# Routing of the common experts pair by pair in the main loop, and a threshold found two bits a round

## The edit

- The common experts' routing moves into the pair loop. VectorE gets `route` (the chosen expert of 128 tokens) and `place_rows` (the row number in DRAM), and TensorE a tenth attention step (k = 9) of two small bf16 matmuls that count the tokens of each expert. `tally` carries the counts from pair to pair.
- The softmax weights are computed by GpSimd (`weights`, with powers in place of the exponential), which then scatters the 128 rows of that pair at once.
- Each expert has a fixed region of 32 tiles in `xc_dram`. A list, `tile_row`, made by `common_tiles` when the last count is there, tells where each common tile lies, and the load of a tile reads its row number from it. SyncE clears one tile of each region in each turn of the loop.
- The second weights of the common experts are loaded when the last pair's first layer is done, those of the unique ones later in the finish; before, all were loaded after the last logits.
- The threshold takes 14 rounds of two bits with three candidates each. None runs ahead of the first tile; they run in the first five steps of two tiles.
- The places of several other small steps in `EXTRA` change.

```diff
+REGION = PAIRS
+COMMON_ROWS = (NE * REGION + 2) * P
...
 EXTRA = {0: {"early": "a4", "late": "c-2 c-1"},
-         1: {"mid": "n-0 c0 c1", "late": "n-1"},
-         2: {"early": "z", "half": "n-2", "even": "y c2 a5", "last": "c3"},
-         3: {"first": "s c4 a6", "last": "c5"},
+         1: {"mid": "n-0 n-1 c0 c1"},
+         2: {"early": "z n-2", "half": "y c2", "late": "a5", "last": "c3 c4 s a6"},
+         3: {"late": "c5"},
          4: {"last": "x6"},
-         5: {"early": "c6 c7 n00", "half": "n01 a7", "late": "a8"},
-         6: {"early": "n02", "even": "c8 a0 b c9 w c10"},
-         7: {"half": "x0", "last": "c11 c12"},
-         8: {"half": "a1", "mid": "n10 n11 n12 c13 a2"},
-         9: {"late": "a3 c14 c15"},
-         10: {}}
+         5: {"early": "c6 n00 c7 n01 a7", "even": "a8", "mid": "r", "last": "c8"},
+         6: {"early": "n02 a9 c9 q", "mid": "a0 b w c10"},
+         7: {"mid": "x0", "late": "c11"},
+         8: {"half": "a1", "mid": "n10 n11 c12 c13 a2", "late": "n12"},
+         9: {"late": "a3", "last": "c14"},
+         10: {"first": "c15"}}
...
...
+        if k in (8, 9):
+            out.append((ROUTING[k - 8], (n, k)))
...
-    todo = [(0, 8)] + [(1, k) for k in range(ATT)]
+    todo = [(0, 8), (0, 9)] + [(1, k) for k in range(ATT)]
...
+            def clear(part, row, tiles, n):
+                sp.dma_start(part[bass.ds(row, tiles * P), :].rearrange("(a p) n -> p a n", p=P),
+                             zrow[:, ROW - n:ROW].unsqueeze(1).to_broadcast([P, tiles, n])).then_inc(cleared, 16)
...
+            def clear_turn(i):
+                for e in range(NE):
+                    clear(xc_dram, i * P + e * REGION * P, 1, ROW)
+            clear_turn(0)
             with sp.Fori(0, PAIRS - 1) as i:
                 sp.wait_ge(xn_ready, i + 1)
                 load_pair(i + 1)
-            sp.wait_ge(logits_done, 1)
+                sp.wait_ge(cleared, i * (16 * NE) + 16 * (UNIQUE // 2 + 1 + NE))
+                clear_turn(i + 1)
+            def load_down(e):
...
+            sp.wait_ge(y_ready, (PAIRS - 1) * NS + AT[1, 7] + 1)
+            for e in range(NE):
+                load_down(e)
+            sp.wait_ge(y_ready, (PAIRS - 1) * NS + max(k for k in range(NS, NS + NLAST) if slot_of(k) == (4, 0)) + 1)
...
+            for e in range(NE, 2 * NE):
+                load_down(e)
...
             def load_tile(t, k, kind):
-                source, n = ((xc_dram[bass.ds(t * P, P), :], ROW) if kind == "common"
-                             else (xu_dram[bass.ds((t - COMMON) * P, P), :], XROW))
+                if kind == "common":
+                    row = sp.value_load(tile_row[0:1, bass.ds(t, 1)], min_val=0, max_val=COMMON_ROWS - P)
+                    source, n = xc_dram[bass.ds(row, P), :], ROW
+                else:
+                    source, n = xu_dram[bass.ds((t - COMMON) * P, P), :], XROW
...
-            sp.wait_ge(placed, 1)
+            sp.wait_ge(listed, 1)
...
+            def then(ins):
+                steps[0] += 1
+                ins.then_inc(pool_seq, 1)
+                pool_e.wait_ge(pool_seq, steps[0])
+            def weights(n):
+                j = n - DEPTH
+                by_kind = [a.rearrange("p (u e) -> p u e", u=2) for a in (lg[:], power[:])]
+                pool_e.wait_ge(dve_seq, n * ATT_LINKS + LINK0 + (LINKS_AT[8] + 2))
+                then(nc.gpsimd.tensor_tensor(by_kind[1], by_kind[0], best[:].unsqueeze(2).to_broadcast([P, 2, NE]),
+                                             ALU.subtract))
+                then(nc.gpsimd.tensor_tensor(power[:], euler, power[:], ALU.pow))
+                then(nc.gpsimd.tensor_tensor(half_sum[:], by_kind[1][:, :, 0:2], by_kind[1][:, :, 2:4], ALU.add))
+                then(nc.gpsimd.tensor_tensor(prob[:, 0, :], half_sum[:, :, 0], half_sum[:, :, 1], ALU.add))
+                then(nc.gpsimd.tensor_tensor(prob[:, 1, :], prob[:, 0, :], minus[:, 0:2], ALU.pow))
+                then(nc.gpsimd.tensor_tensor(prob[:, 2, :], prob[:, 1, :], minus[:, 0:2], ALU.pow))
+                pool_e.wait_ge(att_sb, n * ATT + 8 + 2)
+                if j >= 0:
+                    nc.gpsimd.tensor_tensor(rows[:, place(j), ROW - 1:ROW], prob[:, 2, 0:1], prob[:, 1, 0:1], ALU.mult)
+                    nc.gpsimd.tensor_tensor(wm[:, j:j + 1], prob[:, 2, 1:2], prob[:, 1, 1:2], ALU.mult)
+                    nc.gpsimd.tensor_tensor(value[:, :, j], hot[:, 0:NE], prob[:, 1, 0:1].to_broadcast([P, NE]), ALU.mult)
+                    last = nc.gpsimd.tensor_tensor(picked[:, :, j], hot[:, NE:2 * NE], valid_sb[:].to_broadcast([P, NE]),
+                                                   ALU.mult)
+                else:
+                    last = nc.gpsimd.tensor_tensor(half_sum[:, :, 0], prob[:, 2, :], prob[:, 1, :], ALU.mult)
+                last.then_inc(weighted, 1)
+                if j >= 0:
+                    pool_e.wait_ge(weighted, n + 2)
+                    pool_e.wait_ge(dest_ready, n + 1)
+                    pool_e.wait_ge(cleared, 16 * (UNIQUE // 2 + 1 + NE * (j + 1)))
+                    nc.gpsimd.indirect_dma_start(xc_dram, offset(ap=dest_c[:, n:n + 1], axis=0), rows[:, place(j), :], None,
+                                                 bounds_check=COMMON_ROWS - 1, oob_is_err=False).then_inc(scattered[0], 16)
...
+            for i in range(PAIRS):
+                if i:
                     token_rstd(i - 1, 6)
                 token_rstd(i, 0)
...
+                if i:
+                    weights(i - 1)
...
...
+                elif what == "att" and k[1] == 9:
+                    weights(PAIRS - 1 + k[0])
...
-            pool_e.wait_ge(placed, 1)
-            for j in range(PAIRS):
-                scatter(0, j)
...
+                elif k == 8:
+                    dve.wait_ge(weighted, i + 1)
+                    link(nc.vector.tensor_tensor(lg[:], ps_a[:, 0:2 * NE], br_sb[:], ALU.add), base)
+                    return
                 else:
-                    last = nc.vector.tensor_tensor(lg_flat[:, bass.ds(i * 2 * NE, 2 * NE)],
-                                                   ps_a[:, 0:2 * NE], br_sb[:], ALU.add)
+                    link(nc.vector.tensor_tensor(spot[:], ps_a[:, 0:NE], tally[:], ALU.add), base)
+                    last = nc.vector.scalar_tensor_tensor(tally[:], ps_a[:, NE:2 * NE], live[:, bass.ds(i, 1)], tally[:],
+                                                          ALU.mult, ALU.add)
                 last.then_inc(att_sb, 1)
+            def route(i):
+                links[0] = LINK0 + LINKS_AT[8] + 1
+                base = i * ATT_LINKS
+                lg_by, order_by, hot_by = [a[:].rearrange("p (u e) -> p u e", u=2) for a in (lg, order_of, hot)]
+                link(nc.vector.tensor_reduce(best[:], lg_by, AX_X, ALU.max), base)
+                link(nc.vector.tensor_tensor(order_by, lg_by, best[:].unsqueeze(2).to_broadcast([P, 2, NE]),
+                                             ALU.is_equal), base)
+                link(nc.vector.tensor_tensor(order_of[:], order_of[:], prior, ALU.mult), base)
+                link(nc.vector.tensor_reduce(first[:], order_by, AX_X, ALU.max), base)
+                nc.vector.tensor_tensor(hot_by, order_by, first[:].unsqueeze(2).to_broadcast([P, 2, NE]),
+                                        ALU.is_equal).then_inc(att_sb, 1)
+            def place_rows(i):
+                links[0] = LINK0 + LINKS_AT[9] + 1
+                base = i * ATT_LINKS
+                link(nc.vector.tensor_tensor(spot[:], spot[:], hot[:, 0:NE], ALU.mult), base)
+                link(nc.vector.tensor_reduce(spot_sum[:], spot[:], AX_X, ALU.add), base)
+                nc.vector.tensor_scalar(dest_c[:, bass.ds(i, 1)], spot_sum[:], padding, None, ALU.add).then_inc(dest_ready, 1)
...
-            logit = [lg[:, DEPTH:DEPTH + PAIRS, NE * u:NE * (u + 1)] for u in range(2)]
-            for u in range(2):
-                then(nc.vector.tensor_reduce(row(3 + u), logit[u], AX_X, ALU.max))
-                then(nc.vector.tensor_tensor(mat(1 + u), logit[u].rearrange("p j e -> p e j"), rep(row(3 + u)), ALU.subtract))
-                then(nc.vector.tensor_scalar(rt[:, 5 + u, :], rt[:, 1 + u, :], 0.0, None, ALU.is_equal))
-            nc.vector.memset(spare(), 0.0).then_inc(shifted, 1)
-            dve.wait_ge(exp_done, 1)
-            for u in range(2):
-                then(nc.vector.tensor_reduce(row(3 + u), mat(1 + u).rearrange("p e j -> p j e"), AX_X, ALU.add))
...
+            def common_tiles():
+                then(nc.vector.tensor_tensor(cnt[:, 6, :], tally[:], start_of, ALU.subtract))
+                expert_tiles()
+                tile_experts(0)
+                then(nc.vector.tensor_scalar(cnt[:, 5, :], cnt[:, 7, :], -1.0, float(REGION), ALU.mult, ALU.add))
+                at_t, before_t = later[:, 0, 0:COMMON], iota_sb[:, 0:COMMON]
+                for e in range(1, NE):
```

(147 more changed lines are left out.)

135 lines of the change are left out of this document (63 added, 72 removed).

## The computation

```python
h = tok(x)                                   # seven convolutions with layernorm and gelu, projection to 192
h = h + attn(layernorm(h))                   # linear attention without softmax, 12 heads, 62 tokens a signal
h = h + ffn(layernorm(h))

def ffn(h):                                  # h: 3968 tokens x 192; 4 common and 4 unique experts, 192 -> 768 -> 192
    pc = softmax(h @ Wsc + bsc); pmax_c = max(pc); route_c = argmax(pc)
    dropped = rank of the token by falling pmax_c within its expert >= capacity      # capacity = 992
    common = expert_mix(h, route_c, W1c, b1c, W2c, b2c) * (pmax_c / pmax_c)
    pu = softmax(h @ Wsu + bsu); route_u = argmax(pu)
    unique = expert_mix(h, route_u, W1u, b1u, W2u, b2u) * (pmax_u / pmax_u)
    return common + dropped * unique
```

## The kernel as it stood

| | us |
|---|---|
| median of 3 runs | 2598.72 |
| lowest, highest | 2597.36, 2600.11 |
| profiled execution, its own time | 2598.76 |
| span of the profile | 2596.6 |
| TensorE matmul busy | 2326.0 (90%) |
| VectorE busy | 1700.6 (65%) |
| ScalarE busy | 1438.7 (55%) |
| GpSimd busy | 209.9 (8%) |

### One profiled run, no edit

One profiled execution on the slowest core, in us unless ns is written; L12 is line 12 of the kernel. 1 busy time (PEld: TensorE's weight loads), 2 busy tenths in 40 slices (PEclk: granted clock), 3 DMA queues, 4 the chain that ended last, 5 costly groups with the idle time before them and its releaser, 6 DMA issues. The chain is left out here.

```text
span 2596.6 us, 54982 instructions
## 1 busy us (share of the span) xinstructions
PE 2326.0 (90%) x16042; PEld 1311.9 (51%) x16043; DVE 1700.6 (65%) x4271; ACT 1438.7 (55%) x2685; POOL 209.9 (8%) x243
## 2 busy tenths in 40 slices
PE   3999999999999999999999999999999865188998
PEld 1444444444444444444444444444444433188898
DVE  2677777777777777777777777777777644445222
ACT  1566666666666666666666666666666421033444
POOL 2000000000000000000000000000000000412644
PEclk8999999999999999999999999999999975599999
DMA  7000000000000000000000000000000000555764
GB/s 203 6 6 5 5 5 5 5 5 5 5 5 5 5 6 7 7 5 5 5 5 5 5 5 5 5 5 5 5 5 0 1 1 22 187 149 168 241 199 131
DMA packets 72551, 94.32 MB, mean 36 GB/s; under 512 B 30697, under 2 KB 61002, under 8 KB 72384
## 3 DMA queue, kind: packets, MB, share of 16 engines
q1 hardware_dynamic: 64608, 78.63, 10.8%
q0 software_dynamic: 7904, 15.20, 1.6%
HBM read 71.85 MB, written 25.10 MB: 37 GB/s over the span
## 5 line engine op out<-in xcount | busy, mean ns | idle before, releaser
L1370 PE MATMUL ps_y<-pool 128*128 128x500 f32 x1816 | 908.8, 603 | 7.5 <-DVE pool L990 5.4
L777 ACT ACTIVATE pool<-pool,aff_sb 128x500 f32<-128x500 f32 (+2 forms) x557 | 429.0, 770 | 259.5 <-DVE pool L1011 258.4
L767 ACT ACTIVATE pool<-pool 128x500 f32<-128x500 f32 (+2 forms) x592 | 338.6, 572 | 339.1 <-DVE pool L998 247.8
L1011 DVE TENSOR_TENSOR pool<-pool,ps_r 128x500 f32<-128x500 f32 (+2 forms) x592 | 359.8, 608 | 170.1 <-PE ps_r L1447 162.3
L998 DVE TENSOR_TENSOR pool<-ps_y,pool 128x500 f32<-128x500 f32 x454 | 307.6, 678 | 214.5 <-PE ps_y L1370 174.3
L1370 PE MATMUL ps_c<-pool 128*128 128x500 f32 (+2 forms) x1004 | 415.9, 519 | 13.4 <-ACT pool L761 4.6
L1370 PEld LDWEIGHTS ps_y<-pool 128*128 128x128 f32 x1816 | 295.7, 190 | 232.9 <-issue 143.6
L1447 PEld LDWEIGHTS ps_r<-parts,select_sb 128*128 128x128 bf16 x2368 | 150.4, 99 | 327.4 <-issue 227.3
L990 DVE TENSOR_TENSOR pool<-pool 128x500 f32<-128x500 f32 x454 | 286.4, 672 | 12.8 <-ACT pool L745 12.8
L1447 PE MATMUL ps_r<-parts,select_sb 128*128 128x125 bf16 (+2 forms) x2368 | 219.6, 214 | 77.7 <-DVE pool L1011 69.8
L1370 PEld LDWEIGHTS ps_c<-pool 128*128 128x128 f32 x1004 | 171.0, 195 | 144.0 <-issue 88.1
(11 more groups left out here) (230 smaller groups left out, 2896.0 us busy)
## 6 DMA issues: line engine op xcount, KB each, us to landing
pool<-in_w SPq DMA_DIRECT2D x62, 579.0 KB, 3.8
pool<-in_xt SPq DMA_DIRECT2D x480, 19.5 KB
xc_dram<-rows SPq DMA_DIRECT2D x17, 386.0 KB, 5.8
pool<-xc_dram SPq DMA_DIRECT2D x34, 193.0 KB
pool<-in_w SPq DMA_DIRECT2D x8, 576.0 KB, 8.4
xu_dram<-rows SPq DMA_DIRECT2D x14, 194.0 KB, 6.4
pool<-xu_dram SPq DMA_DIRECT2D x28, 97.0 KB
pool<-xc_dram SPq DMA_DIRECT2D x34, 64.0 KB
```

Of the source, the lines that this page charges most:

```text
L767: nc.scalar.activation(sq[:, k % 2, 0:n], ycp[:, k % YCOPIES, 0:n], ACT.Square).then_inc(sq_done, 1)
L777: nc.scalar.activation(dst, src, ACT.Identity if layer == 7 else ACT.Gelu, bias=aff_sb[:, 1, layer:layer + 1], scale=aff_sb[:, 0, layer:la ...
L1011: nc.vector.tensor_tensor(nrm[:, k % 2, 0:n], ycp[:, k % YCOPIES, 0:n], ps_r[:, 0:n], ALU.mult).then_inc(norm_done, 1)
L1370: return mm(wide(bank), w, rows, start=start, stop=stop)
```

## Measured

New time over old: 1.0128, so slower.

The kernel after takes 2630.95 us (median of 4 runs, 2627.49 to 2636.15) against 2598.04 us before; the ratio is 1.0128 with a 95% interval of 1.011 to 1.0146. It is slower by 33 us, where 2573 us had been predicted. The two profiled executions have spans of 2634.3 and 2596.6 us.

What follows compares the result with a forecast made beforehand. The prediction took TensorE as the pair loop's limit, busy 915.64 of 960 us. It summed 2598.7 - 53 + 10 + 13 + 4 = 2572.7, predicting 2573 us with a range of 2554 to 2593.

Steps and rivals of the forecast that it cites:

- The gap: Between last logits and first expert tile: only one tile of routing follows, so the tile starts 53 us sooner.
- The loop: Pair loop: some eleven added VectorE operations, 2 us or more a pair, mostly hidden; 0.4 us a pair exposed, 13 us.
- How long a small operation is: Pair loop: each of VectorE's some eleven added operations takes about 0.17 us, plus their waits.
- The finish: After the loop: five more attention steps, partly in series, and the next token's power waiting behind `weights` on GpSimd: 10 us.
- The rounds: Threshold rounds in the experts' first five steps: three times as many elements a round, TensorE waiting for VectorE's count: 4 us.
- The way to the other side: Loop: TensorE waits grow, 1.5 us a pair or more, 48 us; finish and rounds 10 to 14; 2604 us; slower 0.07.

## Afterwards

### Why the prediction was wrong

The prediction summed four terms: 53 us saved between the last logits and the first tile, 10 lost in the finish (from the last pair's start to the last logits), 13 in the pair loop, 4 in the threshold rounds. Measured from the two traces they are 52.8, 12.5, 70.3 and 7.6. The loop's term was too small by a factor of five, and that turned a gain of 26 us into a loss of 33.

**The gap.** Right. Before, VectorE worked 23 us on the routing after the last logits and GpSimd then issued 32 scatters one after the other until 2265 us. After, one tile of routing and one scatter follow the last logits, and the first tile is transposed 15.62 us after them instead of 68.37. One price in it was wrong without harm: GpSimd's ten small operations were put at 0.55 us and up each. Seven took 0.18 to 0.33 us and the three powers 0.70 to 1.65, from 2284.35 to 2289.30 us, so 5 us together, near ten times 0.55. That this part came out is luck.

**The loop, the main cause.** The step that failed: TensorE idles 3 us a pair, so it has room to hide some eleven small VectorE operations of 2 us or more, and 0.4 us a pair is exposed. The pair went from 62.44 to 64.86 us, by 2.42. The idle time was no room: it was itself mostly time in which TensorE waited for VectorE. In a pair of the kernel before that began at 1006.59 us, TensorE's three longest waits are these:

```profile
1025.90 0.39 PE L1447 MATMUL ps_r<-parts,select_sb 128*128 128x125 bf16 x4 [0.25 <-DVE pool L1011]
1030.13 1.16 PE L1342 MATMUL ps_w<-pool 64*128 64x125 f32 x16 [0.20 <-DVE parts L971]
1050.96 0.40 PE L1447 MATMUL ps_r<-parts,select_sb 128*128 128x125 bf16 x4 [1.67 <-DVE pool L1011]
```

The longest one, 1.67 us, comes 44 us into the pair. It did not shrink when the pair grew elsewhere (1.64 us in the kernel after). The routing went into the stretch from 19 to 26 us, where the waits are 0.25 and 0.20 us. The mean over the loop (VectorE busy for 73%) hides two kinds of stretches. These are windows of 3.1 us of one pair before; the third figure after the length is VectorE's:

```profile
1025.25:1028.36 3.11, 2.86 (x14) 1.47 (x13) 2.98 (x7) 3.02 (x5) 0.00 (x0) 1.00 0.00 0
1028.36:1031.47 3.11, 2.91 (x38) 1.61 (x38) 2.96 (x10) 0.92 (x2) 0.00 (x0) 1.00 0.00 0
1040.80:1043.91 3.11, 3.11 (x31) 1.83 (x28) 1.85 (x3) 2.85 (x5) 0.00 (x0) 1.00 0.03 6
1059.46:1062.57 3.11, 3.11 (x33) 1.36 (x32) 1.55 (x3) 1.44 (x3) 0.00 (x0) 1.00 0.00 0
```

The change put the choice of expert into the stretch of the first two windows, where VectorE is busy for 2.98 and 2.96 of 3.11 us and TensorE already waits for it, and the count and the row number right behind. There each operation moves everything behind it on VectorE, then ScalarE's squares, then TensorE. The proof is a kernel before with the new places of the steps and ten unused VectorE operations of the same kind in the same places, and nothing else of the change: 64.79 us a pair. Of the 2.42 us, the new places alone make 0.69 (the kernel before with only them took 63.13 us a pair, 2618 us in all), the ten operations 1.66 (they take 2.0 us from start to end), and what is left for TensorE's two matmuls, GpSimd, the scatters and the clears together is 0.07. TensorE's granted clock has a share in these means, as it dips to its lower level in some pairs. A pair without a dip takes 62.21 us before, 63.00 with the new places alone, 64.57 with the ten unused operations too and 64.45 after, so the same two steps stand out: 0.79 and 1.57. A kernel after with VectorE's and TensorE's routing left out took 63.85 us a pair, 0.72 over the new places alone. In pairs without a dip 0.37 of that is left, near what the two of the ten operations that it kept would cost (an estimate); the rest goes with more dips, 11 against 3. The same ten operations in two gaps of VectorE in the kernel before, with the steps in their old places, left the pair at 62.44 us and the time at 2600 us (ratio 0.9999 to 1.0022). So the loss is the place, not the amount of work. The Trainium skill, Perfetto Trace Analysis, section Optimization Strategy, says to look for the gaps of the engine to be sped up within the regime of interest and for what ends each. Read that way, the trace before shows the two gaps of 0.25 and 0.20 us in the stretch that took the routing, both ended by VectorE.

Another theory fell too: that the new places alone did it, or did nothing. They cost 0.69 us a pair, yet with the steps back in their old places and the routing put between them the loop took 66.58 us a pair. TensorE then waited 1.7 us a pair for VectorE to read the count from the bank that all attention steps share, and the clock dipped in 24 of 27 pairs; the three without a dip took 64.93 us.

**How long a small operation is.** The prediction took 0.17 us each, and eleven of them; there are ten. The trace after has 0.15 to 0.22 us for tiles of 1 to 8 numbers a partition, and about 0.20 us from one start to the next in a chain. Operations on two tiles of 125 numbers a partition (line 1060, for one) take 0.29. The Trainium skill, VectorE: DVE Perf Modes, section on the TRN2 errata, says that every VectorE operation on SBUF pays a fixed cost beside its length; by that, the trace agrees: eight numbers cost over half of what 125 do, so ten tiny operations a pair cost far more than their numbers do, where the routing before handled 32 tiles in one operation of 128 numbers.

**The finish.** The size was near (10 predicted, 12.5 measured), and both reasons given for it are seen in the trace after; how the 12.5 us split between them is not shown. The first was five more attention steps, part of them in series. TensorE waited for the choice of expert (`hot`) ahead of its count in the finish, in total, times and longest:

```profile
PE ps_a L1591 <- DVE hot L1023: 11.0, 4, 4.7
```

The kernel before has no such step. Its wait for the logits (4.0 us) is gone from the trace after, so this makes about 7 us more. The second reason was GpSimd: the square root of the next token stands behind the weights and the scatter in GpSimd's queue. VectorE's normalisation waited 0.67 us for it before and 3.54 after. Before, and then after:

```profile
2181.82 0.38 DVE L889 TENSOR_SCALAR pool<-pool,mv,trs 128x192 f32<-128x192 f32 x1 [0.67 <-POOL trs L664]
```

```profile
2263.50 0.38 DVE L968 TENSOR_SCALAR pool<-pool,mv,trs 128x192 f32<-128x192 f32 x1 [3.54 <-POOL trs L712]
```

Over the whole finish VectorE's waits for that root are 6.0 us before and 12.3 after. With GpSimd's powers left out they were 6.3 us and the finish took 266.67 us, 3.5 less. That difference is weak: one execution was traced of each kernel, and four kernels with the old finish (before, the new places alone, and the two with ten unused operations) have 253.86 to 257.79 us. With routing taken off VectorE and TensorE, and the five steps gone, the finish took 272.46 us; but VectorE's waits for the root grew then too, to 4.93 us at most, so that run decides nothing about the steps.

**The rounds.** 7.6 us between the first tile and the end, 4 predicted. TensorE waits for VectorE's count 1.70 us in one step where it had waited 0.74, and 5.7 us in all where it was 3.1. That is 2.6 us; where the other 5 come from was not isolated.

The way to the other side that the prediction named (each TensorE wait in the loop grows with VectorE's in-order work, 1.5 us a pair or more, 2604 us) is close to what happened, at 2.4 us a pair, of which the new places alone made 0.69. It was not each wait that grew: the longest stayed at 1.6 to 1.7 us, while waits in the first 28 us of the pair were added or grew. A slower kernel was given a chance of 7%, though TensorE's named waits in the loop before, 60 us in 27 pairs, nearly all for VectorE, were there to be read.

### What to carry to other kernels

Before moving work into a loop, cut one turn of the loop into windows and read the busy time of the engine that will do the work in the window where it will stand; the mean over the loop does not show it. Ask also what ends the idle time of the busiest engine: if it waits for the engine that gets the new work, that time is no room for it. Ten small VectorE operations cost some 50 us (2618 to 2668 us) in a stretch where VectorE was full and nothing that could be measured in its gaps, so the place in the order decides what an operation costs. And work spread over turns of a loop gives up what batching had saved: ten operations on at most eight numbers a partition in each of 32 pairs replace some fifty between the last logits and the first tile (VectorE runs 85 there before and 33 after).

### What the runs showed of the hardware

- TensorE's granted clock dips inside the loop in some pairs, in nearly every kernel here at one place, behind the longest wait of the pair (1.64 us for line 1116 in the kernel after). The windows of the kernel after show it, first with the wait, then behind it, and the same stretch of another pair without a dip:

```profile
697.40:700.40 3.00, 1.96 (x9) 1.66 (x10) 1.62 (x5) 2.31 (x6) 0.00 (x0) 0.72 0.00 0
700.40:703.40 3.00, 3.00 (x25) 1.58 (x24) 0.62 (x2) 1.87 (x5) 0.00 (x0) 0.71 0.00 0
633.97:636.97 3.00, 3.00 (x28) 1.97 (x28) 1.02 (x2) 2.31 (x5) 0.00 (x0) 1.00 0.00 0
```

  1.00 is the level of 2.4 GHz; 0.72 and 0.71 mean that the lower one, 1.2 GHz, held for part of the window. Such a pair is 1.2 us longer (65.68 against 64.47). Of 27 pairs 5 had a dip before, 9 after, 3 with the new places alone, 5 with the ten unused operations in either place, 8 without GpSimd's powers, 11 without the routing. In the kernel after with the old places 24 had one, and 22 of its 25 dips stand behind the added wait of 1.69 us for the count. The wait of 1.64 us is there in every pair and the dip only in some; why their number changes is open.
- GpSimd's power is slow for its size: 1.65 us for 8 numbers a partition and 0.70 for 2, where its additions take 0.20. Nothing of it reached the loop's time: without the powers a pair took 64.84 us, with them 64.86. They ran in the part of the pair that did not grow.
